# Node tiles shifted by 64 nodes, and an edge check moved and split, in a graph layer with a routed feed-forward block

**Trace summary.** One profiled execution on the slowest core, in us unless ns is written; L12 is line 12 of the kernel. 1 busy time (PEld: TensorE's weight loads), 2 busy tenths in 40 slices (PEclk: granted clock), 3 DMA queues, 4 the chain that ended last, 5 costly groups with the idle time before them and its releaser, 6 DMA issues.

```text
span 797.6 us, 14514 instructions
## 1 busy us (share of the span) xinstructions
PE 720.7 (90%) x4571; PEld 664.9 (83%) x4571; DVE 511.3 (64%) x1210; ACT 437.0 (55%) x916; POOL 483.4 (61%) x512
## 2 busy tenths in 40 slices
PE   1259999999999999999999999999999599999993
PEld 1158988998998999899899989989997499999993
DVE  6487657666775766776576576666651467767763
ACT  5346566566556656656665665665550465544550
POOL 5467777776776777677677777767700063443441
PEclk9999999999999999999999999999999799999997
DMA  8953333333333333333333333333314100000000
GB/s 263 327 152 106 103 100 100 104 102 94 104 102 92 100 104 102 93 100 103 96 100 106 98 96 105 101 93 103 103 47 173 54 2 28 13 27 26 26 13 30
DMA packets 38623, 75.64 MB, mean 95 GB/s; under 512 B 7918, under 2 KB 22782, under 8 KB 38554
## 3 DMA queue, kind: packets, MB, share of 16 engines
q0 software_dynamic: 19968, 54.55, 23.7%
q1 hardware_dynamic: 18074, 19.41, 7.4%
q10 hardware_dynamic: 512, 0.85, 0.4%
HBM read 68.30 MB, written 6.48 MB: 94 GB/s over the span
## 4 chain that ended last, share of the span: by engine, by line
PE 65%; DVE 10%; issue 8%; ACT 7%; ACTq 4%; DMA 3%; DVEq 1%; POOL 1%; SPq 0%; POOLq 0%
PE ps L1179 30%; PE ps L1162 16%; PE ps L1122 6%; PE ps L1123 6%; PE ps L1124 6%; DVE lo L824 6%; ACT hi L558 3%; ACTq L564 2%; ACTq L569 2%; DMA x<-in_x_dram 1%; DVE ps L834 1%; ACT xn L536 1%; ACT acc L581 1%; ACT ring L571 1%; DVEq L830 1%
## 5 line engine op out<-in xcount | busy, mean ns | idle before, releaser
L421 POOL DMA_INDIRECT gath<-xn_d,idx_col x416 | 406.1, 976 | 151.6 <-issue 110.1
L1179 PE MATMUL ps<-w,ring 128*128 128x256 f32 (+1 forms) x1600 | 369.5, 381 | 0.0
L1179 PEld LDWEIGHTS ps<-w,ring 128*128 128x128 f32 (+1 forms) x1600 | 293.2, 189 | 39.5 <-issue 0.2
L824 DVE SCALAR_TENSOR_TENSOR lo<-gath,norm_col,hi 128x256 fp32r<-128x256 f32 x416 | 184.0, 481 | 131.8 <-ACT hi L558 131.8
L1162 PE MATMUL ps<-sel,hi 128*128 128x176 f32 (+2 forms) x832 | 193.8, 315 | 38.1 <-DVE lo L824 37.9
L571 ACT ACTIVATE ring<-ps 128x896 f32 (+1 forms) x139 | 129.9, 935 | 164.4 <-DVE ps L834 164.0
L558 ACT ACTIVATE hi<-gath,norm_col 128x256 fp32r<-128x256 f32 x416 | 180.4, 501 | 14.7 <-DMA gath<-xn_d,idx_col 14.6
L1162 PEld LDWEIGHTS ps<-sel,hi 128*128 128x128 f32 x832 | 139.5, 199 | 49.2 <-issue 42.5
L1162 PE MATMUL ps<-sel,lo 128*128 128x176 f32 (+2 forms) x832 | 171.2, 288 | 0.0
L818 DVE TENSOR_TENSOR sel<-iota,ps 128x816 fp32r<-128x816 f32 (+1 forms) x139 | 138.0, 993 | 0.0
L1162 PEld LDWEIGHTS ps<-sel,lo 128*128 128x128 f32 x832 | 133.9, 199 | 0.0
(11 more groups left out here) (150 smaller groups left out, 584.6 us busy)
## 6 DMA issues: line engine op xcount, KB each, us to landing
gath<-xn_d,idx_col POOLq DMA_INDIRECT x416, 2.8
w<-in_L_gnn_weight_dram SPq DMA_DIRECT2D x16, 256.0 KB, 5.9
w_all<-in_L_ffn_W_dram SPq DMA_DIRECT2D x8, 512.0 KB, 7.7
out_dram<-o SPq DMA_DIRECT2D x12, 256.0 KB, 2.1
x<-in_x_dram SPq DMA_DIRECT2D x2, 640.0 KB, 8.0
xn_d<-xn SPq DMA_DIRECT2D x2, 640.0 KB, 3.6
w_raw<-in_L_ffn_W_dram SPq DMA_DIRECT2D x2, 512.0 KB, 4.1
x<-in_x_dram SPq DMA_DIRECT2D x1, 768.0 KB, 8.2
```

What stands on the lines that cost most here:

```text
L421: nc.gpsimd.indirect_dma_start(out=gath[:, slot, :], out_offset=None, in_=xn_d, in_offset=bass.IndirectOffsetOnAxis(ap=idx_flat[:, j:j + 1 ...
L824: V.scalar_tensor_tensor(out=lo[:, j % (2 * GT), :], in0=gath[:, j % (4 * GT), :], scalar=norm_flat[:, j:j + 1], in1=hi[:, j % (2 * GT), : ...
L1179: done = mm(bank[4 + t % 2][0:n, 0:D], agg[:, h, r, col:col + n], w[:, r, h, :], start=k == 0, stop=k == UNITS - 1)
```

**Old kernel.**

- median of 3 runs: 799.17 us (796.98 to 799.46)
- profiled execution: its own time: 799.41 us
- its span in the profile: 797.6 us
- TensorE matmul busy: 720.7 us (90%), 4571 instructions
- VectorE busy: 511.3 us (64%)
- ScalarE busy: 437.0 us (55%)
- GpSimd busy: 483.4 us (61%)
- chain that ended last: PE 65%, DVE 10%, issue 8%, ACT 7%
- in it, the units of transform (L1179): 30%
- in it, the sums by node and relation (L1162): 16%

**Computes.**

```python
def _L0_gnn_ref(h, weight, norm, src, dst, rel_type):
    transformed = jnp.einsum('ni,rio->rno', h, weight)
    msg = transformed[rel_type, src] * norm
    return jax.ops.segment_sum(msg, dst, num_segments=h.shape[0])
...
x = x + _L0_gnn_ref(_layernorm(x), L0_gnn_weight, edge_weight1, src, dst, edge_type_16)
x = x + _L0_ffn_ref(_layernorm(x)[None], L0_ffn_Wr, ...)[0]
# ffn: router on the mean of all nodes, top 2 of 8 experts,
# W1 (256x512), gelu, W2 (512x256), weighted sum, residual, layer norm
```

**Patch.** Node tile 0 now holds 64 rows of zeros and nodes 0 to 63, tile 1 nodes 64 to 191, and so on; the last of the 25 tiles has 117 nodes instead of 53. The ring, the plan, the loads, the stores and the general path are shifted by the same 64. The first 64 columns of the ring are zeroed by VectorE in group 0, and two more transfers load and store the half tile. Tile 0 may be transformed in the same group in which its last edges are known to be in the ring's reach, one group earlier than the rule for other tiles. `misses` runs in eleven parts, one after each of groups 20 to 30, in place of all at once after group 1; the two small matmuls that sum its result stand before tile `CHECK_TILE`, and VectorE sets the flag with that tile's `add_messages`. `w0`, `b1_rows` and the arrays of the check lie higher in the region that `xl` shares with them.

```diff
-NT = -(-N_NODES // P)
-LAST = N_NODES - (NT - 1) * P
+
+OFF = P // 2
+NT = -(-(N_NODES + OFF) // P)
+LAST = N_NODES + OFF - (NT - 1) * P
...
+GROUPS_FOR = [min([g for g in range(1, NGR) if first_node(g) + OFF >= P * (t + 1)] + [NGR]) for t in range(NT)]
+
+TILES_BEFORE = [max(0, int(last_node(g) + OFF - RN) // P + 1) if last_node(g) + OFF >= RN else 0 for g in range(NGR)]
+
+CROSSES = [int(PACE * g + drift(g) + GN + OFF) // RN > int(max(0, first_node(g)) + OFF) // RN for g in range(NGR)]
...
-        while at < NT * UNITS and at - start < PER_GROUP and GROUPS_FOR[at // UNITS] < g:
+        while at < NT * UNITS and at - start < PER_GROUP and GROUPS_FOR[at // UNITS] < g + (at < UNITS):
...
+FIRST_CHECK = 20
+CHECK_TILE = next(t for t in range(NT) if GROUPS_FOR[t] > FIRST_CHECK + 12)
...
+        def rows_in(t0, t1):
+            return x_in[t0 * P - OFF:t1 * P - OFF, :].rearrange("(t p) d -> p t d", p=P)
...
+                if b == 0:
+                    sp.dma_start(x[OFF:P, 0, :], x_in[0:P - OFF, :]).then_inc(x_in_sem[0], 16)
+                first, end = max(t0, 1), min(t1, NT - 1)
+                sp.dma_start(x[:, first:end, :], rows_in(first, end)).then_inc(x_in_sem[b], 16)
...
+                    sp.dma_start(xn_d[0:P - OFF, :], xn[OFF:P, 0, :]).then_inc(xn_stored, 16)
+                first = max(t0, 1)
+                sp.dma_start(xn_tiles[:, first - 1:t1 - 1, :], xn[:, first:t1, :]).then_inc(xn_stored, 16)
...
+            nc.gpsimd.memset(x[0:OFF, 0, :], 0.0).then_inc(x_zeroed, 1)
...
+                V.tensor_scalar(place0[:], pl, float(OFF), None, ALU.add).then_inc(dve_meta, 1)
+                V.tensor_scalar(place1[:], pl, float(OFF + FRONT - RN), float(FRONT - GN), ALU.add, ALU.max
+                                ).then_inc(dve_meta, 1)
...
-            def misses():
+            def misses(part):
...
+                if part == 0:
+                    after(V.tensor_scalar(a, key_flat, float(N_RELS * N_NODES), None, ALU.is_lt))
+                elif part == 1:
+                    for i in range(GT):
+                        V.scalar_tensor_tensor(out=a[:, i:N_TILES:GT], in0=win_flat[:, i:N_TILES:GT],
+                                               scalar=float(N_RELS * WINS[i]), in1=a[:, i:N_TILES:GT], op0=ALU.is_ge,
+                                               op1=ALU.mult).then_inc(dve_meta, 1)
+                    meta[0] += GT
+                    dve.wait_ge(dve_meta, meta[0])
+                elif part == 2:
...
+                if t == CHECK_TILE:
+                    V.tensor_scalar(flag[:, 0:1], bank[4 + t % 2][0:1, 384:385], 0.5, None, ALU.is_gt
+                                    ).then_inc(flag_ready, 1)
...
+                    dve.wait_ge(xn_stored, 16 * len(XBLOCKS) + 16)
+                    V.memset(agg[:, :, :, 0:OFF], 0.0).then_inc(ring_zeroed, 1)
...
-                if gr == 1:
-                    misses()
-                if gr == 4:
-                    dve.wait_ge(flag_ps, 1)
-                    V.tensor_scalar(flag[:, 0:1], bank[6][0:1, 64:65], 0.5, None, ALU.is_gt).then_inc(flag_ready, 1)
+                misses(gr - FIRST_CHECK)
...
+                    if t == CHECK_TILE and k == 0:
+                        pe.wait_ge(flag_cols, 2)
+                        mm(bank[4 + t % 2][0:1, 384:385], fl_col[:, 0:1], ones[:, 0:1], start=True, stop=False)
+                        mm(bank[4 + t % 2][0:1, 384:385], fl_col[0:1, 1:2], ones[0:1, 0:1], start=False, stop=True)
...
+                        pe.wait_ge(ring_zeroed, 1)
...
-                if gr == 3:
-                    pe.wait_ge(flag_cols, 2)
-                    pe.wait_ge(b1t_ready, 1)
-                    mm(bank[6][0:1, 64:65], fl_col[:, 0:1], ones[:, 0:1], start=True, stop=False)
-                    mm(bank[6][0:1, 64:65], fl_col[0:1, 1:2], ones[0:1, 0:1], start=False, stop=True
-                       ).then_inc(flag_ps, 1)
```

More of the change, by code:

```diff
@@ L63, in last_node @@
     return min(PACE * g + drift(g) + GN - 1, N_NODES - 1 + GN)
-GROUPS_FOR = [min([g for g in range(1, NGR) if first_node(g) >= P * (t + 1)] + [NGR]) for t in range(NT)]
-TILES_BEFORE = [max(0, int(last_node(g) - RN) // P + 1) if last_node(g) >= RN else 0 for g in range(NGR)]
-CROSSES = [int(PACE * g + drift(g) + GN) // RN > int(max(0, first_node(g))) // RN for g in range(NGR)]
+GROUPS_FOR = [min([g for g in range(1, NGR) if first_node(g) + OFF >= P * (t + 1)] + [NGR]) for t in range(NT)]
+TILES_BEFORE = [max(0, int(last_node(g) + OFF - RN) // P + 1) if last_node(g) + OFF >= RN else 0 for g in range(NGR)]
+CROSSES = [int(PACE * g + drift(g) + GN + OFF) // RN > int(max(0, first_node(g)) + OFF) // RN for g in range(NGR)]
 UNITS = N_RELS * KH
@@ L108, in gnn_ffn @@
             gamma_in, beta_in, out):
-    xn_d = nc.dram_tensor("xn_d", [NT * P, D], F32, kind="Internal").ap()
-    xn_tiles = xn_d.rearrange("(t p) d -> p t d", p=P)
+    xn_d = nc.dram_tensor("xn_d", [NT * P - OFF, D], F32, kind="Internal").ap()
+    xn_tiles = xn_d[P - OFF:, :].rearrange("(t p) d -> p t d", p=P)
     ctx = ExitStack()
@@ L136, in gnn_ffn @@
         xl = at("xl", [P, 2 * NG, D], F32, r_xl)
[L137 to L140, removed]
+        r_check = r_xl + 4 * 16 * D
+        w0 = at("w0", [P, NGR], F32, r_check)
+        b1_rows = at("b1_rows", [N_EXPERTS * NF, P], F32, r_check + 576)
+        fl = at("fl", [P, 2, N_TILES], F32, r_check + 1088)
+        fl_row = at("fl_row", [1, 8, NGR + 1], F32, r_check + 4416)
         ident = sb("ident", [P, P])
@@ L259, in gnn_ffn @@
         x_zeroed, rows_filled, ident_ready = sem("x_zeroed"), sem("rows_filled"), sem("ident_ready")
+        ring_zeroed = sem("ring_zeroed")
         pool_step, consts_ready = sem("pool_step"), sem("consts_ready")
@@ L265, in gnn_ffn @@
             sem("floats_ready"), sem("meta_tp"), sem("idx_copied"), sem("meta_copied"), sem("dve_meta"))
-        dst_ready, w0_ps, flag_cols, flag_ps, places_ready, keys_ready, flag_ready = (
-            sem("dst_ready"), sem("w0_ps"), sem("flag_cols"), sem("flag_ps"), sem("places_ready"),
+        dst_ready, w0_ps, flag_cols, places_ready, keys_ready, flag_ready = (
+            sem("dst_ready"), sem("w0_ps"), sem("flag_cols"), sem("places_ready"),
             sem("keys_ready"), sem("flag_ready"))
@@ L323, in _ @@
             for b, (t0, t1) in enumerate(XBLOCKS):
[L324 to L329, removed]
+                if b == 0:
+                    sp.dma_start(x[OFF:P, 0, :], x_in[0:P - OFF, :]).then_inc(x_in_sem[0], 16)
+                first, end = max(t0, 1), min(t1, NT - 1)
+                sp.dma_start(x[:, first:end, :], rows_in(first, end)).then_inc(x_in_sem[b], 16)
+            sp.wait_ge(x_zeroed, 2)
+            sp.dma_start(x[0:full, NT - 1, :], x_in[N_NODES - LAST:N_NODES - LAST + full, :]).then_inc(x_in_sem[-1], 16)
+            sp.dma_start(x[full:LAST, NT - 1, :], x_in[N_NODES - LAST + full:N_NODES, :]).then_inc(x_in_sem[-1], 16)
             for b, (t0, t1) in enumerate(XBLOCKS):
                 sp.wait_ge(xn_ready, t1)
-                sp.dma_start(xn_tiles[:, t0:t1, :], xn[:, t0:t1, :]).then_inc(xn_stored, 16)
+                if b == 0:
+                    sp.dma_start(xn_d[0:P - OFF, :], xn[OFF:P, 0, :]).then_inc(xn_stored, 16)
+                first = max(t0, 1)
+                sp.dma_start(xn_tiles[:, first - 1:t1 - 1, :], xn[:, first:t1, :]).then_inc(xn_stored, 16)
             for r in range(N_RELS):
@@ L349, in _ @@
                 sp.wait_ge(xl_ready, NT)
-                sp.dma_start(x[:, 0:NT - 1, :], x_in[0:(NT - 1) * P, :].rearrange("(t p) d -> p t d", p=P)
-                             ).then_inc(fb_x, 16)
-                sp.dma_start(x[0:LAST, NT - 1, :], x_in[(NT - 1) * P:N_NODES, :]).then_inc(fb_x, 16)
+                sp.dma_start(x[OFF:P, 0, :], x_in[0:P - OFF, :]).then_inc(fb_x, 16)
+                sp.dma_start(x[:, 1:NT - 1, :], rows_in(1, NT - 1)).then_inc(fb_x, 16)
+                sp.dma_start(x[0:LAST, NT - 1, :], x_in[N_NODES - LAST:N_NODES, :]).then_inc(fb_x, 16)
             sp.wait_ge(idx_ready, 1)
@@ L359, in _, with store_out @@
                 sp.dma_start(b2_pair[0:1, k, :], b2_in[bass.ds(e, 1), :]).then_inc(b2_got, 16)
-            def store_out(gi, b, full_group):
+            def store_out(gi, b):
                 sp.wait_ge(o_ready, gi + 1)
[L363 to L370, removed]
-                for b in range(2):
[L372 to L376, removed]
+                sp.dma_start(out[bass.ds(gi * TG - OFF, TG), :].rearrange("(s p) d -> p s d", p=P),
+                             o[:, b, :, :]).then_inc(out_written[b], 16)
+            sp.wait_ge(o_ready, 1)
+            sp.dma_start(out[0:P - OFF, :], o[OFF:P, 0, 0, :]).then_inc(out_written[0], 16)
+            sp.dma_start(out[P - OFF:TG - OFF, :], o[:, 0, 1, :]).then_inc(out_written[0], 16)
+            store_out(1, 1)
+            with sp.Fori(1, NG // 2 - 1) as i:
+                for b in range(2):
+                    store_out(2 * i + b, b)
```

(75 more changed lines are left out.)

**Outcome.** New time over old: 0.976, so faster.

The changed kernel takes 779.66 us (median; 778.5 to 780.53) beside 799.28 us of the kernel before (four executions; the 799.17 us above is the median of three of them): ratio 0.976, 95% interval 0.9737 to 0.9783, 19.6 us faster. The profiled execution spans 778.6 us where it was 797.6 us.

The account below looks back on a forecast made before the run. Edge groups set the pace, bound by TensorE with six units, by the ScalarE and VectorE loop without units. Gains of 2.6 + 6.9 + 0.7 = 10.2 us, less costs, left about 8.5 us: 790.7 us, range 787.0 to 795.5.

Parts of the forecast that it names:

- the tail: After the last group: 44 units left instead of 60, pure TensorE time; 16 units give back 6.9 us.
- the opening: At the start: without the check after group 1, group 8's sums start at 68.4 us, 2.6 us earlier.
- the sum: Predicted gains over the whole kernel: 2.6 + 6.9 + 0.7 = 10.2 us, before the costs set against it.
- in steady state TensorE has no gap there: Groups with six units: TensorE sets the pace, 3.99 us a step, 2.59 us units and 1.40 us sums.
- are hardly shorter: Groups 8 to 138: holding eight units fewer was to give only 0.7 us.
- a group with two units or none: Between opening and tail: such a group still takes 3.3 us, limited by the loop through ScalarE and VectorE.
- 117 rows cost what 53 did: Last tile: its cost stays the same with more rows, as each matmul streams 256 columns.
- What was set against it: Costs: check parts on VectorE, 0.5 to 1.5 us; zeroing, one more load and store in the opening, 0.5 us.
- the check's parts on VectorE: Groups 20 to 30: parts up to 1 us each against 0.7 us of loop slack, costing 0.5 to 1.5 us.
- the opening's zeroing and extra transfers: Opening: zeroing the ring's first columns and one more load and store were to cost 0.5 us.

**Why the prediction was wrong.**

The kernel became 19.6 us faster; 8.5 us (790.7 us) were predicted, with a range down to 787.0 us. Of the 19.0 us of the profiled span, 7.1 us came at the tail and 2.3 us in the opening, both near their terms. The other 9.6 us came between them, where the prediction had 0.7 us. The main cause there is one that the sum did not hold: TensorE's gaps where the ring of 384 nodes wraps. In those groups ScalarE copies the window to both ends of the ring and the loop through ScalarE and VectorE takes 4.64 us a group, longer than TensorE's 3.99 us. In the kernel before TensorE waited 13.2 us there in all; in the changed one it waits 4.5 us.

- **The step that failed** was "in steady state TensorE has no gap there", with the conclusion that the groups between opening and tail "are hardly shorter", 0.7 us. That was read from two groups near 80 us, and every other group was priced the same. From the ninth group to the last the kernel took 516.1 us and then 506.5 us, 9.6 us less, and TensorE's idle time in it fell from 13.2 to 5.2 us. A second part of the same term was off as well: a group with two units or none was to take 3.3 us, so that the eight units fewer in this part were worth next to nothing. Away from the wraps a group with two units takes 2.26 us, and the eight units are an estimated 3.4 us of the 9.6 (0.43 us each); 6.2 us are left for the gaps. No run took these eight units out by themselves.
- **What made the gaps shrink** is how the shift moves the plan against the wraps. Before, the first group behind the four groups with two copies had two units, and the copies of a finished tile's rows (`keep`) fell in front of the next group's `hi`; after, it has four units and `keep` falls a group later. With `keep` alone moved by one group in the kernel before, it took 793.58 in place of 799.71 us, and the waits fell to 9.2 us. With two units taken out of that group in the changed kernel and put back six groups later, it took 784.16 us, 4.5 us more, and the waits rose to 10.1 us. With the second ring copy left out of the kernel before, so that nodes behind the wrap lacked their sums, it took 782.2 us and had no such wait left. So the double copies are the cause of the gaps, and units and `keep` set their size. This holds for the six later wraps, where the waits went from 10.1 to 1.0 us; at the first they did not shrink (3.1 us before, 3.5 us after).
- **Opening**: 2.6 us predicted, 2.3 us measured, and that it came so close is luck. The 2.6 us were to show at the start of group 8, at 68.4 us; it started at 70.92 us, 0.1 us ahead of the kernel before. Group 4's sums were to end at 53.8 us and ended at 56.16 us: they took 2.76 us there and not the 1.40 us of later groups, because TensorE still worked at half its later rate, and the group had started late. The 2.3 us appear one group later. In the kernel before, group 8, the first with units, was slow for the same reason, 6.18 us and not 3.99. The two errors nearly cancelled.
- **Tail**: 6.9 us predicted for 16 units, 7.1 us measured. That 117 rows cost what 53 did was right (13.98 and 14.02 us).
- **What was set against it** was 0.5 to 1.5 us for the check's parts on VectorE and 0.5 us for the opening's zeroing and extra transfers. The first did not show: between 110 and 300 us, where groups 20 to 30 with the parts of the check lie, the trace of the changed kernel has no wait of TensorE over 0.3 us. The second did, and is inside the 2.3 us: with the shift taken out of the changed kernel group 4 started at 52.08 us, with it at 53.40 us.
- **The split between the two halves of the change**: with the check alone moved and split the kernel took 796.62 us (3.1 us faster), and with the shift alone 785.05 us (14.7 us). Together 17.8 us of the 19.6. The remaining 1.8 us were not followed up. They are near the spread of the runs, and falls of TensorE's clock blur them: in the profiled execution with the check alone it fell three times at gaps of the wraps, in that of the kernel before once.

An expectation on the way fell too. In the kernel before, four units moved from the two groups ahead of the last wraps to the group behind them were to give some 10 us and gave 1.7 us (798.01 us), about what one fall of the clock costs, which the profiled kernel before has and this one has not. The stretch in which the loop sets the pace begins earlier than was assumed, so the units stayed inside it.

**What to carry to other kernels.**

Two periodic things, a plan with short steps and a ring with slow ones, cost more where they fall together: before pricing a change that shifts one against the other, list every step of the bottleneck's idle time over the whole loop, not two typical steps. A stretch in which another loop is slower is priced as a whole: its length comes from that loop, and work of the bottleneck counts only if it moves into or out of the stretch. And where a change moves a plan, count what each step holds at the slow places, as well as how much is left for the end.

**What the runs showed of the hardware.**

TensorE runs at half its later rate in the opening. After a wait, two matmuls of 176 columns began 0.50 us ahead of the next two up to 53.40 us in the changed kernel and up to 71.04 us in the one before; later it is 0.27 us. The change comes in the middle of the first units: their matmuls begin 0.43 us apart up to 75.90 us in the kernel before and up to 56.98 us in the changed one, and 0.22 us apart behind it. TensorE had worked since 71.04 us and 53.40 us without a recorded wait. That is a step from the 1.2 GHz to the 2.4 GHz level. The column of the granted clock does not show it by itself, because the trace's list of that clock has its first entry only then, at 75.87 us and at 56.95 us, both at full clock; ahead of the first entry the column reads 1.00 whatever the matmuls do. In the view of windows, first the changed kernel:

```profile
44.00:56.00 12.00, 9.67 (x39) 8.39 (x39) 7.39 (x16) 6.87 (x15) 9.26 (x10) 1.00 0.46 140
106.00:112.00 6.00, 5.49 (x23) 4.76 (x24) 5.06 (x12) 3.59 (x8) 4.64 (x5) 0.72 0.35 101
```

then the changed kernel with two units moved out of the group behind each wrap, whose list begins at 44.08 us:

```profile
44.08:50.90 6.82, 3.96 (x27) 3.18 (x26) 4.06 (x10) 3.31 (x7) 5.24 (x6) 1.00 0.55 168
50.90:57.73 6.83, 5.31 (x21) 4.66 (x20) 4.91 (x12) 4.32 (x9) 5.06 (x6) 0.50 0.36 100
```

There column and matmuls agree in the opening: a pair of 176 columns takes 0.43 us at 49.71 us and 0.70 us at 53.11 us. So the 1.00 from 44 to 56 us in the changed kernel, where pairs took 0.70 us, says that nothing was recorded, and the duration of a known matmul is the better test. The Trainium skill, page "TensorE: Matmul & The Clock Gate", section "What's actually happening", says that the array is at 1.2 GHz by default and that activity releases it to 2.4 GHz. The durations agree with it.

From 106 to 112 us the column shows a fall, to a mean of 0.72, after waits of 0.43, 0.98 and 2.13 us before three successive groups. Six units took 4.44 us there in place of 2.75. The kernel before paid the same once, from 528 to 534 us, behind a wait of 1.66 us; its other waits of this kind, up to 2.68 us, had no such fall in that execution. So a gap at a wrap can cost 1.7 us more than its own length, but not each does.
